# Token-routed experts: setup and four groups in one unrolled block, weights split just ahead of use

### Which function is being tuned?

```python
weights = _router_weights(x, Wr, temperature)      # sigmoid, zone, top-2 fallback, normalised
gate = jnp.einsum('btd,edf->ebtf', x, Wg)          # E = 8, D = 256, F = 256
up = jnp.einsum('btd,edf->ebtf', x, Wu)
gate = gate.at[:NL].add(jnp.einsum('btd,edr,erf->ebtf', x, Ga, Gb))   # NL = 2, R = 64
up = up.at[:NL].add(jnp.einsum('btd,edr,erf->ebtf', x, Ua, Ub))
mid = jax.nn.silu(gate) * up
out = jnp.einsum('ebtf,efd->ebtd', mid, Wd)
out = out.at[:NL].add(jnp.einsum('ebtf,efr,erd->ebtd', mid[:NL], Da, Db))
return jnp.einsum('bte,ebtd->btd', weights, out)
```

### What does the change do?

Setup and the four rounds become one block without a loop and without barriers inside it. `g` counts 32 passes (group times expert), and the products of pass g+1 stand ahead of the down products of pass g across groups too. In the first group the experts' weights are split while the products run, two experts ahead for gate and up; VectorE makes the first two low parts, GpSimd the other 22. The experts with a low-rank addition come last in the order, and the low-rank products stand among those of the first group, first in the banks of the down products and then in the bank of the turns. The router's weights are loaded in the attention block; the down weights of the two low-rank experts are loaded into a slot of the gate and up weights once that one is split. The routing of the first group stands on VectorE in two halves, before and after the first expert's elementwise work.

```diff
-                for k in range(3):
-                    for e in range(NLORA):
...
-                first_router.zones(dve)
-                lows(0, 0)
-                lows(0, 1)
...
-                for e in range(4, NE):
-                    lows(1, e)
...
-                for e in range(POOL_LOWS, NE):
-                    down_low(dve, nc.vector, e)
...
-                for e in range(NE):
-                    highs(2, e)
...
-        with nc.Fori(0, GROUPS // 2) as i:
-            round_(i * 2, 0, i * 2 + 1)
...
-            round_(i * 2 + 1, 1, i * -2 + 2)
...
+                next_weights.load_router(sp)
...
+        EXPERT_ORDER = list(range(NLORA, NE)) + list(range(NLORA))
+        PLAIN = NE - NLORA
+        wd = sb("wd", [P, PLAIN, FC, HID])
+        wd_lora = raw[:, :, EXPERT_ORDER[2]]
+        silu, product = [raw[:, k, EXPERT_ORDER[0]:EXPERT_ORDER[0] + FC].rearrange("p e c f -> p e (c f)")
+                         for k in range(2)]
...
+        routers = [Router(g) for g in range(GROUPS)]
+        JOBS_IN_DOWN = 3
+        LORA_JOBS = 3 * NLORA
+        PASSES = GROUPS * NE
+        LAST_GROUP = GROUPS - 1
...
+        HIGHS = [(0, 0), (1, 0), (0, 1), (1, 1)]
+        for e in range(NE):
+            HIGHS += [(2, e)] + ([(0, e + 2), (1, e + 2)] if e + 2 < NE else [])
+        POOL_LOWS = HIGHS[2:]
...
+        def turn_at(i):
+            return 3 if i == 0 else 1
...
+        def take_low(engine, eng, k, e):
+            src, rounded, rest_of = parts(k, e)
+            engine.wait_ge(high_done, HIGHS.index((k, e)) + 1)
+            return eng.tensor_tensor(rest_of, src, rounded.bitcast(F32), ALU.subtract)
+        def lora_bank(job):
+            return DOWN[job] if job < JOBS_IN_DOWN else TURN
...
+                sp.wait_ge(low_pool, pool_low(1, 2))
+                for x in range(NLORA):
+                    sp.dma_start(wd_lora[:, x], by_row[:, x]).then_inc(wd_loaded, 16)
...
+                for k, e in POOL_LOWS:
+                    take_low(pool, nc.gpsimd, k, e).then_inc(low_pool, 1)
...
+                take_low(dve, nc.vector, 0, 0).then_inc(low_vector, 1)
+                take_low(dve, nc.vector, 1, 0).then_inc(low_vector, 1)
+                dve.wait_ge(gate_up_weights.router_loaded, 16 * 2)
+                nc.vector.reciprocal(inv_temp[:], temp[:]).then_inc(setup_done, 1)
+                dve.wait_ge(setup_done, 2)
+                routers[0].zones(dve)
+                routers[0].distances(dve)
+                routers[0].in_zone(dve)
+                routers[0].pick_first(dve)
+                mids(0)
+                for job in range(JOBS_IN_DOWN):
+                    add_low_rank(job)
+                routers[0].pick_second(dve)
+                routers[0].fallback(dve)
+                routers[0].weights(dve)
+                for g in range(PASSES):
+                    i, e = g // NE, g % NE
+                    turn = turn_at(i)
+                    if e == 0:
+                        if i == LAST_GROUP:
+                            dve.wait_ge(added, GROUP_TILES * NE)
+                        ahead.statistics(dve, LN[i], next_tile(i))
+                    if g + 1 < PASSES:
+                        mids(g + 1)
+                    if e == turn + 5 and i < LAST_GROUP:
+                        routers[i + 1].weights(dve)
+                    if i == 0 and JOBS_IN_DOWN + e < LORA_JOBS:
+                        add_low_rank(JOBS_IN_DOWN + e)
+                    if e == turn - 1:
+                        ahead.normalise(dve, LN[i], next_tile(i))
+                    add(g)
+                    if e == turn:
+                        ahead.take_low(dve, LN[i], ps[:, TURN, :], 0, (i + 1) % 2)
+                    if e == turn + 1:
+                        ahead.take_low(dve, LN[i], ps[:, TURN, :], 1, (i + 1) % 2)
+                    if i < LAST_GROUP:
+                        if e == turn + 2:
+                            routers[i + 1].zones(dve)
+                            routers[i + 1].distances(dve)
+                        if e == turn + 3:
+                            routers[i + 1].in_zone(dve)
+                            routers[i + 1].pick_first(dve)
+                        if e == turn + 4:
+                            routers[i + 1].pick_second(dve)
+                            routers[i + 1].fallback(dve)
+                            if e == NE - 1:
+                                routers[i + 1].weights(dve)
...
+                for k in range(2):
+                    act.wait_ge(gate_up_weights.loaded[k], 16)
+                    take_high(k, 0)
+                take_high(0, 1)
+                routers[0].sigmoid(act)
+                take_high(1, 1)
+                routers[0].weightings(act)
+                for g in range(PASSES):
+                    i, e = g // NE, g % NE
+                    turn = turn_at(i)
+                    silus(g)
+                    if i == 0:
+                        if e == 0:
+                            act.wait_ge(wd_loaded, 16)
+                        take_high(2, e)
+                    mid_highs(g)
...
+                    if i == 0 and e + 2 < NE:
+                        take_high(0, e + 2)
+                        take_high(1, e + 2)
...
+                def gate_up(g):
+                    for m in range(FC):
+                        if g >= 1:
+                            pe.wait_ge(silu_ready, FC * (g - 1) + m + 1)
+                        if g < NE and m == 0:
+                            weights_split(0, g)
+                        hidden_product(GATE[m], 0, g, m, gate_ready)
+                        if g >= 1:
+                            pe.wait_ge(product_ready, FC * (g - 1) + m + 1)
+                        if g < NE and m == 0:
+                            weights_split(1, g)
+                        hidden_product(UP[m], 1, g, m, up_ready)
...
+                pe.wait_ge(gate_up_weights.router_loaded, 16 * 2)
+                routers[0].logits(pe)
+                gate_up(0)
...
+                for job in range(JOBS_IN_DOWN):
+                    low_rank(job)
+                for g in range(PASSES):
+                    i, e = g // NE, g % NE
+                    turn = turn_at(i)
+                    if g + 1 < PASSES:
+                        gate_up(g + 1)
+                    if i == 0 and JOBS_IN_DOWN + e < LORA_JOBS:
+                        if e == 0:
+                            pe.wait_ge(routers[0].R["z_ready"], 1)
+                            pe.wait_ge(lora_taken, JOBS_IN_DOWN)
+                        low_rank(JOBS_IN_DOWN + e)
+                    if e == turn:
+                        if i == 0:
+                            pe.wait_ge(lora_taken, LORA_JOBS)
+                        else:
+                            pe.wait_ge(routers[i].R["z_ready"], 1)
+                        ahead.turn(pe, LN[i], r.ident, ps[:, TURN, :], 0)
+                    if e == turn + 1:
+                        pe.wait_ge(LN[i]["ln_taken"], 1)
+                        ahead.turn(pe, LN[i], r.ident, ps[:, TURN, :], 1)
+                    if e == turn + 2 and i < LAST_GROUP:
+                        pe.wait_ge(LN[i]["ln_taken"], 2)
+                        routers[i + 1].logits(pe)
+                    down(g)
```

### Where does the old version spend its time?

How to read it: one execution, slowest core, us unless ns; L and a number is a source line. 1 busy time by engine, 2 the same in 40 slices (tenths; PEclk the granted TensorE clock), 3 DMA queues, 4 the chain that set the end, 5 groups by cost and what they waited for, 6 DMA issues and landing times. The chain is left out here.

```text
span 1272.9 us, 26581 instructions
## 1 busy us (share of the span) xinstructions
PE 1132.4 (89%) x9988; PEld 973.3 (76%) x9988; DVE 856.0 (67%) x2447; ACT 638.7 (50%) x1595; POOL 183.6 (14%) x220
## 2 busy tenths in 40 slices
PE   3999999999999974999979999836898898998787
PEld 2898899899889973888868888724777787776666
DVE  4777467557656748666546666569888888877442
ACT  4644444444444424433424243246688877876331
POOL 0422222132222211000000000120022201221100
PEclk9999999999999995999989999667879988888789
DMA  9010000000000002000000000210000000000034
GB/s 301 23 45 1 1 1 2 1 2 1 1 1 1 1 27 65 1 1 1 1 3 1 1 1 1 51 32 28 31 30 31 30 6 27 31 2 3 24 90 136
DMA packets 31150, 32.96 MB, mean 26 GB/s; under 512 B 9404, under 2 KB 26412, under 8 KB 31020
## 3 DMA queue, kind: packets, MB, share of 16 engines
q1 hardware_dynamic: 31020, 31.22, 8.0%
HBM read 29.04 MB, written 2.17 MB: 25 GB/s over the span
## 5 line engine op out<-in xcount | busy, mean ns | idle before, releaser
L1141 PE MATMUL b_ps<-ln_high,b_high 128*128 128x512 f32 x256 | 101.8, 398 | 28.2 <-PEq L60 21.3
L363 DVE TENSOR_TENSOR a_ps<-a_ps,causal 128x256 f32<-128x256 f32 x128 | 54.7, 427 | 100.4 <-PE a_ps L633 100.3
L1044 DVE TENSOR_TENSOR gate_up_raw<-gate_up_raw,b_ps 128x512 f32<-128x512 f32 x64 | 43.3, 686 | 92.8 <-PE b_ps L1141 60.8
L681 PE MATMUL a_ps<-a_wo_high,a_oT 128*128 128x256 f32 x512 | 101.7, 283 | 0.1
L1141 PE MATMUL b_ps<-ln_low,b_high 128*128 128x512 f32 x256 | 101.4, 396 | 0.0
L1141 PE MATMUL b_ps<-ln_high,b_low 128*128 128x512 f32 x256 | 101.4, 396 | 0.0
L1100 ACT ACTIVATE gate_up_raw<-b_ps 128x512 f32<-128x512 f32 x64 | 37.5, 599 | 122.1 <-PE b_ps L1141 122.0
L1168 PE MATMUL b_ps<-b_wd_high,b_mid 128*128 128x256 f32 x512 | 96.4, 283 | 0.0
L506 ACT ACTIVATE a_probs<-a_ps,a_negmax 128x128 f32<-128x128 f32 x128 | 47.1, 368 | 88.7 <-DVE a_negmax L369 79.4
L518 ACT CAST a_oT<-a_ps 128x512 fp32r<-128x512 f32 x64 | 37.6, 588 | 107.6 <-PE a_ps L659 107.6
L346 POOL TENSOR_TENSOR a_probs<-a_probs,a_inv 128x256 f32<-128x256 f32 x64 | 40.3, 629 | 339.6 <-DVE a_inv L383 339.6
(11 more groups left out here) (407 smaller groups left out, 3084.4 us busy)
## 6 DMA issues: line engine op xcount, KB each, us to landing
c_a_all<-a_scratch SPq DMA_DIRECT2D x8, 768.0 KB, 3.7
d_main<-in_D_main SPq DMA_DIRECT2D x14, 256.5 KB
x<-in_hidden SPq DMA_DIRECT2D x4, 512.0 KB, 10.7
a_raw<-in_A_q SPq DMA_DIRECT2D x4, 512.0 KB, 8.2
gate_up_raw<-in_A_o SPq DMA_DIRECT2D x1, 2048.0 KB, 14.1
gate_up_raw<-in_B_g SPq DMA_DIRECT2D x1, 2048.0 KB, 12.2
gate_up_raw<-in_B_u SPq DMA_DIRECT2D x1, 2048.0 KB, 8.4
b_wd<-in_B_d SPq DMA_DIRECT2D x1, 2048.0 KB, 8.5
```

Source lines behind the costliest of these rows:

```text
L363: nc.vector.tensor_tensor(diagonals, diagonals, r.causal[:].rearrange("p (o k) -> p o k", o=1).to_broadcast([P, 2, P]), ALU.add).then_inc( ...
L681: mm = nc.tensor.matmul(ps[:, out_bank(job), 0:HID], opart, wpart, start=(k == 0 and j == 0), stop=(k == QUARTER - 1 and j == len(passes) ...
L1044: nc.vector.tensor_tensor(product[:, m, :], silu[:, m, :], ps[:, UP[m], :], ALU.mult).then_inc(product_ready, 1)
L1141: mm = nc.tensor.matmul(ps[:, bank, :], wpart, xpart, start=(j == 0), stop=(j == len(passes) - 1))
```

### How long did it take before?

| what | value |
|---|---|
| median of 3 runs | 1267.13 us (1266.49 to 1271.07) |
| the profiled execution's own time | 1274.62 us |
| its span in the trace | 1272.9 us |
| busy over the span: PE, DVE, ACT, POOL | 89%, 67%, 50%, 14% |
| 475 to 485 us: PE, DVE, ACT busy; granted clock | 8.95, 6.39, 4.96 us; 0.50 |
| 485 to 495 us | 3.74, 9.45, 5.87 us; 0.50 |
| 495 to 506 us | 0.00, 10.19, 1.45 us; 0.50 |
| 520 to 560 us (inside the first group) | 40.00, 26.92, 16.93 us; 1.00 |
| 645 to 700 us (holds the loop's jump) | 48.09, 28.81, 19.23 us; 0.94 |

### Faster or slower?

Run time went down by 2.7%.

The changed kernel takes 1237.99 us median (1236.53 to 1242.9, 4 runs), the kernel before beside it 1266.81 us (1265.86 to 1271.07, 4 runs): ratio 0.973, 95% interval 0.9679 to 0.9781, so 28.8 us less. The profiled execution took 1242.9 us, 1241.2 us of them in the trace.

What follows compares the result with a forecast made beforehand. The prediction took TensorE to bound the expert stage: 44 us removed (setup stop, joints, half clock), less 5 us of low-rank matmuls and 4 us of stalls, net about 35 us, giving 1232 us, range 1221 to 1246.

Steps and rivals of the forecast that it cites:

- Start of the products: Start of the expert stage: with router weights loaded and one gate and up block split, products begin about 32 us earlier.
- Low-rank matmuls: Now among the expert products: 24 of them at full clock give back about 5 us.
- Joints between groups: Between expert groups: stops of 3.7 us and 6.9 us at the loop's jump go, plus 1.5 us for half clock.
- Collisions of GpSimd with VectorE: First group: GpSimd's 22 low-half subtractions slow VectorE operations beside them, giving back 4 us of TensorE stalls.
- The sum: Whole kernel: 44 us removed less what is given back, net about 35 us, so 1232 us.
- The way to a slower kernel that was named: First group: collisions through all eight experts exhaust the one-expert lead, giving back over 44 us; about 1269 us, chance 0.02.

### Why was the prediction right, and where its steps were off?

The change makes the kernel faster by 28.8 us (1266.81 to 1237.99 us, ratio 0.973, interval 0.9679 to 0.9781), by 34.3 us on a second chip. The forecast was 1232 us with a range of 1221 to 1246, so the range held and the direction was right. **The main cause is that TensorE no longer stands still behind a setup block.** From the last attention matmul to the first expert product it was 37.3 us before and is 4.1 us now (3.6 to 4.8 us in three more traces of kernels that start this way). With the setup put back as a block of its own and the groups still run on, the kernel took 1266.9 us against 1239.9 us for the whole change on the same chip: 27 us of the medians, and 23 to 25 us of the stage (317.0 us against 293.7 and 291.6), belong to the overlap. The 37.3 us held a wait of 4.2 us for the router's weights, 3.6 us of router matmuls, a wait of 1.0 us for the low-rank factors, the 24 low-rank matmuls for 10.6 us at half clock, and a last wait of 17.6 us for the split. What each of these would give alone was not run. The row of the low-rank matmuls, from the kernel before:

```profile
478.14 10.60 PE L945 MATMUL b_ps<-b_lora_b,b_lora_a 64*128 64x256 f32 x24 [1.05 <-DMA b_lora_b<-in_B_db]
```

- **Start of the products, priced at 32 us: right.** It measured 33.2 us. One gate and one up block split are enough to start; the router's weights are already there, and the 16 logit matmuls take 2.43 us.
- **Low-rank matmuls, priced at 5 us: right.** All 24 took 5.1 us of TensorE's time. Not priced was a wait for their factors, which are loaded behind 1.5 MB of down weights. It depends on the clock: in the trace whose first products ran at half clock there was none, in one at full clock TensorE was ready 2.1 us before the last factor landed. Against the run with the setup apart the products grew by 285.2 - 277.4 = 7.8 us: 5.1 of low rank, 1.0 of a wait for ScalarE, and 0.8 because the clock rose later (a mean of 0.71 instead of 0.79 over the first 10 us of products). The last 0.9 us are not accounted for.
- **Joints between groups, priced at 3.7 + 6.9 us of idle time and 1.5 us of half clock, 12 us: mis-sized.** In a second trace of the kernel before, all three joints together are 5.8 us of idle time, with the clock at 1.00 over the loop's jump. This step took the 6.9 us at the jump from a single execution. In that one TensorE began 5 us after ScalarE, while a queue moved two 16 KB blocks of instructions; in the second trace it moved none there and the jump took 2.08 us. Rounds written out with their barriers kept gave ratio 1.0029 (0.9978 to 1.0079), so on average the jump costs at most some 2.8 us more than a plain joint, and 5.5 us of joints stayed: what they cost is the end of a block, 3 x 1.9 us. The 3.3 us at half clock were misread too. A mean of 0.94 over 55 us is 6.6 us at 0.50, for part of which TensorE was idle; the products of the two traces differ by 1.7 us beside the idle time, so the 1.5 us fit that one execution, by luck.
- **A term put at nothing: the routing of the last round.** The kernel before computes in its last round the routing for a group that does not follow, and the changed one leaves it out. That is 16 matmuls less, 1.8 us of TensorE's time. The run with the setup apart leaves it out too: its ratio is 0.9945 (0.9909 to 0.9982) and its stage 317.0 us against 324.6, and those 7.6 us are the 5.8 of joints and these 1.8.
- **Collisions of GpSimd with VectorE, priced at 4 us of stalls: they exist and cost TensorE nothing.** With GpSimd running, a VectorE subtraction of two SBUF operands took 793 ns, without it 688; VectorE lost about 8 us in all. It had that to spare: with all low halves on VectorE itself the products took 284.6 us against 285.2. TensorE's one wait of 1.0 us is there with GpSimd silent as well. The Trainium skill, "SBUF — State Buffer", section "Who interferes with whom", says that VectorE instructions with two SBUF inputs contend with GpSimd instructions that read SBUF, and those with at most one, outside the two-port modes, do not. The trace agrees: the operations that take one input from PSUM took 478 and 687 ns with GpSimd at work and 475 and 684 ns without it.
- **The sum.** From the trace of the kernel before with the short jump, the stage falls from 324.6 to 291.6 or 293.7 us, 31 to 33 us; 35 us were forecast. That the sum came so near is in part luck: the joints were priced 6 us too high and the stalls of 4 us did not come, while 1.8 us of routing were not counted as saved and about 2 us of a wait and of clock not as given back. The forecast counted the saving off the median, and took the rest of the kernel as fixed, which it is not.
- **The way to a slower kernel that was named** (collisions through all eight experts until the one-expert lead runs out, about 1269 us) did not occur: TensorE idled 1.0 us among the products.

Why the first pair of traces shows 39.7 us less of stage and the medians only 28.8: the long jump of that one trace is 6.7 us of it (331.3 against 324.6). The rest is the part behind the stage, the next layer. It has the same instructions in all eight traces (5524 matmuls of TensorE, 1103 operations of VectorE) and took between 469.6 and 479.8 us. In one stretch of equal work the mean granted clock was 0.72 instead of 0.86, and it took 57.8 us instead of 49.8. That was one execution's and not the changed kernel's: in its second trace the same instructions took 52.0 us, in the five others 50.7 to 52.1. A pause of 37 us that let the part begin at the old moment did not shorten it (478.9 us), so its start is not what makes it long. With the rounds written out it took 470.0 us, but in that kernel's fastest run.

The changed kernel's two traces, 479.8 and 475.2 us, both lie above the two of the kernel before, 472.6 and 469.6 us. The times speak against a lasting difference of that size. The 48 runs of the kernel before average 1271.4 us and the eight of the changed one 1239.6 us, 31.8 us apart, which is the stage's 31 to 33 us with nothing given back. That holds if most runs of the kernel before have the short jump, which the written-out rounds support; but the runs come from three chips and the 469.6 us from one of the fastest runs, so a give-back of a few microseconds is not excluded.

### What carries over to other kernels?

A setup block whose results are used one after another is worth taking apart: start the bound engine when its first operands are ready and let the others keep a lead of one or two. Its worth can be read off as the distance between the bound engine's last instruction before and its first one after, less what moves into the stream. When blocks are merged, count the work that falls away with them as well as the waits. An idle time that occurs once in a program and is put down to no other engine ("issue") should be seen in a second trace before it is priced, and the instruction queues looked at beside it. Where the granted clock wanders in a later part, differences of under 1% need many runs or a comparison of the stretch itself, over the same instructions; and the trace of a kernel's fastest run does not stand for the others.

### What did the runs show of the hardware?

- The same loop jump held TensorE for 6.9 us in one execution and 2.08 us in another of the same kernel, the clock of its surroundings at 0.80 and 1.00. At the long one queue q8 moved two 16 KB blocks of instructions and seven more in the turn behind it; at the short one it moved none. The end of a block without a jump held TensorE for 1.7 to 2.2 us.
- One kernel without any change ranged from 1265.27 to 1284.73 us over 48 runs on three chips. In eight traces the part behind the expert stage, with the same instructions, spread over 10 us.
- GpSimd took 1273 to 1296 ns for a 128x512 subtraction of fp32 (medians of its groups in the changed kernel), VectorE 685 ns for the same. Offloading 22 of them freed 15.2 us of VectorE and took back 8 us by collisions.
